# Attention taps from an input turned on the host, with centred weights and moved side work

### What does this kernel compute?

```python
def _layernorm(x, axis=-1, eps=1e-05):
    m = jnp.mean(x, axis=axis, keepdims=True)
    v = jnp.var(x, axis=axis, keepdims=True)
    return (x - m) / jnp.sqrt(v + eps)
...
    w = jnp.einsum('btc,fc->btf', x, w_lin).reshape(B, T, H, K)      # H = 16 heads, K = 31 taps
    w = jax.nn.softmax(w.astype(jnp.float32), axis=-1).astype(x.dtype)
...
    out = jnp.einsum('bhts,bhsr->bhtr', we, xh)                      # we[t, s] = w[t, s - t + 30], else 0
...
    x = x + _layernorm(_L0_attn_ref(_layernorm(x, axis=-1), L0_attn_w_lin), axis=-1)
    x = x + _layernorm(_L0_ffn_ref(_layernorm(x, axis=-1), ...), axis=-1)   # shared MLP + top 2 of 16 experts
```

### What does the change do?

- The host also hands over x turned (`xf_d`, channels on partitions), and SyncE loads it in a stream of its own, three tiles deep. The taps multiply this unnormalised input. The mean over the channels is taken out of the weights instead (`kmean`, a matrix of 1/256, times the weights, subtracted from them), and the factor 1/std is applied as the `scale` of the exponential, now one instruction for each of the two tiles.
- The turns of the normalised input on TensorE and their PSUM tile are gone. The low part is computed on GpSimd out of SBUF, no longer on VectorE. Of the two normalisations in a step one stays on ScalarE, the other goes to GpSimd, both in place in `xt`, which is now four deep.
- The weights are loaded once, as a ring of 32 positions, and doubled when they are split.
- `xbd`, `mask` and `ones` are set in the head, by GpSimd and VectorE, not during the first steps.
- The shared weights are split during the first half's product steps: high parts on ScalarE (steps 2 to 8), low parts on VectorE (steps 16 to 22), no longer on GpSimd.
- The first three or four inputs of the second half are loaded at product step 3 of the first, and SyncE does the taps' part of a mixed step first.
- TensorE's order in a step is: taps of the first tile, turns of the exponentials, taps of the second tile.

```diff
-        wraw = taps_low.put("wraw", [P, CC, 2 * J, HEADS], F32, 0)
         wl = taps_low.put("wl", [P, CC, 2 * J, HEADS], F32R, 0)
         wh = rows.put("wh", [P, CC, 2 * J, HEADS], F32R, 0)
-        xt = rows.put("xt", [P, 2, 2, C], F32, 8192)
-        xn = rows.put("xn", [P, 2, 2, C], F32, 12288)
-        xth = rows.put("xth", [P, 2, 2, C], F32R, 16384)
-        xtl = rows.put("xtl", [P, 2, 2, C], F32R, 20480)
+        xf = rows.put("xf", [P, 3, 2, C], F32, 8192)
+        xtl = rows.put("xtl", [P, 3, 2, C], F32R, 8192)
+        xt = rows.put("xt", [P, 4, 2, C], F32, 14336)
+        xth = rows.put("xth0", [P, 2, C], F32R, 22528), later.put("xth1", [P, 2, C], F32R, 0)
         st = sb("st", [P, 2, 2, 6])
         mv = sb("mv", [P, 2, 2, 2])
-        rstd = sb("rstd", [P, 2, 2])
+        rstd = sb("rstd", [P, 6, 2])
...
+        wraw = yn[:].rearrange("p a b c -> p (a b c)").rearrange("p (c w) -> p c w", c=CC)
+        kmean = xr[:, 0, 0, 0:P]
...
+        def twice(w, c):
+            return w[:, c].rearrange("p (d j) h -> p d (j h)", d=2)
...
+            def load_xf(n):
+                if n > 2:
+                    sp.wait_ge(s["psl_full"], n * 2)
+                sp.dma_start(xf[:, n % 3].rearrange("p u c -> p (u c)"), xf_d[n // NPR, n % NPR]).then_inc(s[f"xf_in{n % 3}"], 16)
+
             def load_x(n):
-                sp.wait_ge(s["xn_ok"], n * 2 + 2)
-                sp.dma_start(xt[:, n % 2], x_blk[n // NPR, :, bass.ds(n % NPR * 2, 2), :]).then_inc(s[f"x_in{n % 2}"], 16)
+                if n > 3:
+                    sp.wait_ge(s[f"xn_out{n % 4}"], n // 4 * 32)
+                sp.dma_start(xt[:, n % 4], x_blk[n // NPR, :, bass.ds(n % NPR * 2, 2), :]).then_inc(s[f"x_in{n % 4}"], 16)
 
             def store_xn(n):
-                sp.wait_ge(s["xn_ok"], n * 2 + 6)
+                sp.wait_ge(s["xn_ok"], n + 1)
+                sp.wait_ge(s["xn1_ok"], n + 1)
                 for u in range(2):
                     sp.dma_start(xn_d[n // NPR * 2 + u, 1:, bass.ds(n % NPR * 2, 2), :],
-                                 xn[64 * u:64 * u + 64, n % 2]).then_inc(s[f"xn_out{n % 2}"], 16)
+                                 xt[64 * u:64 * u + 64, n % 4]).then_inc(s[f"xn_out{n % 4}"], 16)
 
             def load_xs(n):
...
+                if h == 0 and i == 3:
+                    for n in range(NPR, NPR + 3):
+                        load_xf(n)
+                    for n in range(NPR, NPR + 4):
+                        load_x(n)
...
+            nc.gpsimd.memset(xbd[:, 1], 0.0).then_inc(s["places_ok"], 1)
+
+            def places():
+                nc.gpsimd.memset(ones[:], 1.0).then_inc(s["consts"], 1)
+                nc.gpsimd.memset(mask[:], 1.0).then_inc(s["consts"], 1)
+                nc.gpsimd.iota(top.iota[:], pattern=[[-1, E]], base=E, channel_multiplier=0).then_inc(s["consts"], 1)
+                po.wait_ge(s["consts"], 10)
+                po.wait_ge(s["places_ok"], 2)
+                po.wait_ge(s["xn1_ok"], 1)
+                for k in range(HS):
...
+            def low(n):
+                po.wait_ge(s["xth_ok"], n + 1)
+                nc.gpsimd.tensor_tensor(xtl[:, n % 3].rearrange("p u c -> p (u c)"), xf[:, n % 3].rearrange("p u c -> p (u c)"),
+                                        xth[n % 2][:].rearrange("p u c -> p (u c)").bitcast(F32),
+                                        ALU.subtract).then_inc(s["xtl_ok"], 1)
+
+            def normal_second(n):
+                po.wait_ge(s["norm_ok"], n + 1)
+                nc.gpsimd.tensor_scalar(xt[:, n % 4, 1], xt[:, n % 4, 1], rstd[:, n % 6, 1:2], shift[:, n % 2, 1:2],
+                                        ALU.mult, ALU.add).then_inc(s["xn1_ok"], 1)
+
             def taps_step(h, i):
-                at(h, i + 3, scales1)
-                if h == 0:
-                    places(i)
-                if h == 0 and 9 <= i < 13:
-                    part = slice((i - 9) % 2 * FF, (i - 9) % 2 * FF + FF)
-                    po.wait_ge(s["g_hi"], i - 8)
-                    nc.gpsimd.tensor_tensor(gl[:, (i - 9) // 2, part], graw[:, (i - 9) // 2, part],
-                                            gh[:, (i - 9) // 2, part].bitcast(F32), ALU.subtract)
-                if h == 0 and 13 <= i < 16:
-                    po.wait_ge(s["g_hi"], i - 8)
-                    nc.gpsimd.tensor_tensor(dl[:, 2 * i - 26:2 * i - 24], draw[:, 2 * i - 26:2 * i - 24],
-                                            dh[:, 2 * i - 26:2 * i - 24].bitcast(F32), ALU.subtract)
+                if h == 0 and i == -4:
+                    low(0)
+                    scales1(0)
+                    low(1)
+                    normal_second(0)
+                    places()
+                if h == 1 or i > 0:
+                    at(h, i + 1, low)
+                if h == 1 or i > -2:
+                    at(h, i + 2, scales1)
+                    at(h, i + 2, normal_second)
...
-            def low(n):
-                ve.wait_ge(s["xth_ok"], n + 1)
-                nc.vector.tensor_tensor(xtl[:, n % 2].rearrange("p u c -> p (u c)"), psx_pair,
-                                        xth[:, n % 2].rearrange("p u c -> p (u c)").bitcast(F32),
-                                        ALU.subtract).then_inc(s["xtl_ok"], 2)
...
+            def weights_low(k):
+                ve.wait_ge(s["g_hi"], k + 1)
+                whole, high, rest = weight_piece(k)
+                nc.vector.tensor_tensor(rest, whole, high.bitcast(F32), ALU.subtract)
...
-                at(h, i - 1, spread)
-                at(h, i + 1, low)
-                at(h, i + 3, moments)
-                if h == 0 and i == -2:
+                if h == 0 and i == -4:
+                    nc.vector.memset(xbd[:, 0], 0.0).then_inc(s["places_ok"], 1)
+                    moments(0)
+                    ve.wait_ge(s["wm_ok"], 1)
+                    for c in range(CC):
+                        nc.vector.tensor_tensor(wraw[:, c], wraw[:, c], pb[0], ALU.subtract).then_inc(s["w_lo"], 1)
                     for c in range(CC):
                         ve.wait_ge(s["w_hi"], c + 1)
-                        nc.vector.tensor_tensor(wl[:, c], wraw[:, c], wh[:, c].bitcast(F32), ALU.subtract).then_inc(s["w_lo"], 1)
+                        nc.vector.tensor_tensor(twice(wl, c), wraw[:, c, None, :].to_broadcast([P, 2, J * HEADS]),
+                                                twice(wh, c).bitcast(F32), ALU.subtract).then_inc(s["w_lo"], 1)
+                at(h, i - 1, spread)
+                if h == 1 or i > -2:
+                    at(h, i + 2, moments)
 
             def product_step(h, i):
                 at(h, i + 1, masked)
                 at(h, i - 1, divided)
                 at(h, i - 2, moments3)
+                if h == 0 and NCH <= i < NCH + 7:
+                    weights_low(i - NCH)
...
             def weights_high(c):
-                act.wait_ge(s[f"w_in{c}"], 16)
-                nc.scalar.activation(wh[:, c], wraw[:, c], ACT.Copy).then_inc(s["w_hi"], 1)
+                act.wait_ge(s["w_lo"], c + 1)
+                nc.scalar.activation(twice(wh, c), wraw[:, c, None, :].to_broadcast([P, 2, J * HEADS]), ACT.Copy).then_inc(s["w_hi"], 1)
 
             def normal(n):
                 q = n % 2
                 act.wait_ge(s["norm_ok"], n + 1)
+                nc.scalar.activation(xt[:, n % 4, 0], xt[:, n % 4, 0], ACT.Identity,
+                                     scale=rstd[:, n % 6, 0:1], bias=shift[:, q, 0:1]).then_inc(s["xn_ok"], 1)
+
+            def high(n):
+                act.wait_ge(s[f"xf_in{n % 3}"], n // 3 * 16 + 16)
                 if n > 1:
-                    act.wait_ge(s[f"xn_out{q}"], n // 2 * 32)
-                for u in range(2):
-                    nc.scalar.activation(xn[:, q, u], xt[:, q, u], ACT.Identity,
-                                         scale=rstd[:, q, u:u + 1], bias=shift[:, q, u:u + 1]).then_inc(s["xn_ok"], 1)
-
-            def high(n):
-                act.wait_ge(s["psx_full"], n * 2 + 2)
-                nc.scalar.activation(xth[:, n % 2].rearrange("p u c -> p (u c)"), psx_pair, ACT.Copy).then_inc(s["xth_ok"], 1)
+                    act.wait_ge(s["psl_full"], n * 2 + 2)
+                nc.scalar.activation(xth[n % 2][:].rearrange("p u c -> p (u c)"), xf[:, n % 3].rearrange("p u c -> p (u c)"),
+                                     ACT.Copy).then_inc(s["xth_ok"], 1)
+
+            def weights_split(k):
+                whole, high_part, _ = weight_piece(k)
+                nc.scalar.activation(high_part, whole, ACT.Copy).then_inc(s["g_hi"], 1)
 
             def exps(n):
                 act.wait_ge(s["sub_ok"], n * 2 + 6)
-                both = ew[:, n % 2].rearrange("p u g k r -> p (u g k r)")
-                nc.scalar.activation(both, both, ACT.Exp).then_inc(s["exp_ok"], 2)
+                for u in range(2):
+                    one = ew[:, n % 2, u].rearrange("p g k r -> p (g k r)")
```

(167 more changed lines are left out.)

57 lines of the change are left out of this document (26 added, 31 removed).

### Where does the old version spend its time?

How to read it: one execution, slowest core, us unless ns; L and a number is a source line. 1 busy time by engine, 2 the same in 40 slices (tenths; PEclk the granted TensorE clock), 3 DMA queues, 4 the chain that set the end, 5 groups by cost and what they waited for, 6 DMA issues and landing times.

```text
span 1018.1 us, 26583 instructions
## 1 busy us (share of the span) xinstructions
PE 911.0 (89%) x9256; PEld 811.4 (80%) x9256; DVE 825.2 (81%) x2054; ACT 526.8 (52%) x1213; POOL 559.0 (55%) x812
## 2 busy tenths in 40 slices
PE   4997688899767867889999899999999999999995
PEld 3886577788656756778888799999999888888884
DVE  4997999789798967877775588888888679888888
ACT  4893345788234544444444555555555455555552
POOL 3551565622155440058775566666664488786774
PEclk9998898899878879999999999999999999999997
DMA  5632688743268741122230565565567646655654
GB/s 172 191 105 60 178 235 251 232 132 105 69 182 254 221 162 63 52 86 81 69 123 22 115 181 177 174 185 178 172 180 154 195 145 218 212 189 177 196 167 155
DMA packets 155809, 158.16 MB, mean 155 GB/s; under 512 B 52528, under 2 KB 135600, under 8 KB 155696
## 3 DMA queue, kind: packets, MB, share of 16 engines
q1 hardware_dynamic: 120240, 97.19, 31.4%
q0 software_dynamic: 13056, 35.67, 13.1%
q10 hardware_dynamic: 22400, 23.73, 7.5%
HBM read 91.90 MB, written 64.63 MB: 154 GB/s over the span
## 4 chain that ended last, share of the span: by engine, by line
PE 44%; DVE 12%; ACT 4%; issue 1%; DMA 1%; SPq 0%; DVEq 0%; POOL 0%; POOLq 0%; ACTq 0%
PE bank L782 14%; PE bank L1245 11%; PE bank L798 8%; PE bank L1261 5%; PE bank L1230 3%; DVE hf L762 2%; PE bank L1254 1%; PE bank L1131 1%; DVE cx L1491 1%; DVE cff L1443 1%; DVE cff L1448 1%; DVE hl L768 1%; DVE cst L1452 1%; ACT hh L745 1%; ACT cff L752 1%
## 5 line engine op out<-in xcount | busy, mean ns | idle before, releaser
L837 POOL DMA_INDIRECT xg<-yn_scratch,ids x144 | 138.1, 959 | 88.8 <-PE bank L1230 69.8
L1382 POOL DMA_INDIRECT cy<-expert_rows,slots x128 | 141.8, 1107 | 57.2 <-issue 37.0
L782 PE MATMUL bank<-yh,gh 128*128 128x512 f32 x352 | 141.4, 402 | 10.9 <-DVE hf L762 10.9
L782 PE MATMUL bank<-yh,gl 128*128 128x512 f32 x352 | 140.9, 400 | 0.0
L782 PE MATMUL bank<-yl,gh 128*128 128x512 f32 x352 | 140.0, 398 | 0.0
L745 ACT ACTIVATE hh<-hf 128x512 fp32r<-128x512 f32 x96 | 60.8, 633 | 148.0 <-DVE hf L762 148.0
L939 POOL TENSOR_SCALAR in_row<-col,row_f 128x128 fp32r<-128x128 bf16 x128 | 87.7, 701 | 79.1 <-DVE row_f L1053 50.1
L661 PE MATMUL bank<-xbd,am 128*32 128x80 f32 x4096 | 101.4, 263 | 26.4 <-issue 17.0
L661 PEld LDWEIGHTS bank<-xbd,am 128*32 128x32 f32 x4096 | 89.2, 127 | 35.2 <-issue 27.9
L798 PE MATMUL bank<-dh,hh 128*128 128x256 f32 x384 | 108.1, 287 | 2.7 <-DVE hh L768 2.4
L798 PE MATMUL bank<-dl,hh 128*128 128x256 f32 x384 | 106.0, 281 | 0.0
(11 more groups left out here) (185 smaller groups left out, 2617.4 us busy)
## 6 DMA issues: line engine op xcount, KB each, us to landing
expert_rows<-yo SPq DMA_DIRECT2D x144, 128.0 KB
xbd<-xn_scratch SPq DMA_DIRECT2D x128, 72.0 KB, 2.6
xt<-x SPq DMA_DIRECT2D x32, 256.0 KB, 2.9
xn_scratch<-xn SPq DMA_DIRECT2D x64, 128.0 KB, 2.8
xr<-x SPq DMA_DIRECT2D x32, 256.0 KB, 4.2
x_scratch<-x SPq DMA_DIRECT2D x32, 256.0 KB, 4.5
yn_scratch<-yn ACTq DMA_DIRECT2D x32, 256.0 KB, 2.9
ynt_scratch<-ynt ACTq DMA_DIRECT2D x32, 256.0 KB, 3.0
```

The lines of the kernel that those rows point to most:

```text
L782: ins = self.nc.tensor.matmul(self.pb[2 * k + half][:], w[:, c, col:col + P], y[:, n % 2, c, :], start=(j == 0), stop=(j == 5))
L837: return nc.gpsimd.indirect_dma_start(out=to, out_offset=None, in_=yn_d.rearrange("n p c -> (n p) c"), in_offset=bass.IndirectOffsetOnAxis ...
L1382: nc.gpsimd.indirect_dma_start(out=y[:, r, t, j], out_offset=None, in_=yg_d, in_offset=bass.IndirectOffsetOnAxis(ap=slots[:, 2 * unit + t, ...
```

### What were the times without the change?

| | before |
|---|---|
| median of 3 runs | 1016.43 us (1016.27 to 1019.28) |
| the profiled execution | 1019.79 us, span 1018.1 us |
| TensorE busy | 911.0 us, 89% |
| VectorE busy | 825.2 us, 81% |
| GpSimd busy | 559.0 us, 55% |
| ScalarE busy | 526.8 us, 52% |
| mean granted TensorE clock | 0.952 of full |

### What was expected?

The prediction took TensorE, busy 54.80 of 60 us, to set the taps steps. Steps 13, head 4, early loads 1, less 1 for weights' low parts, made 17 us: 999 us, 8 times in 10 between 989 and 1009.

### Did it help?

Run time stayed within half a per cent, down by 0.34%.

| | before | after |
|---|---|---|
| median, 16 runs each | 1016.11 us (1013.97 to 1019.28) | 1012.38 us (1010.63 to 1015.29) |
| the profiled execution | 1019.79 us, span 1018.1 us | 1011.11 us, span 1009.4 us |
| GpSimd busy | 559.0 us | 607.4 us |
| VectorE busy | 825.2 us | 815.5 us |
| mean granted TensorE clock | 0.952 | 0.944 |

The ratio of after to before is 0.9966, with a 95% interval of 0.9956 to 0.9976. The kernel is 3.7 us faster; 17 us had been forecast. The two profiled executions differ by more, 8.7 us, because that of before was 3.7 us over its median and that of after 1.3 us under.

What follows compares the result with a forecast made beforehand.

Steps and rivals of the forecast that it cites:

- TensorE's step in pure taps: Taps phase: without the turns of the normalised input, 0.43 us, one TensorE step goes from 4.12 to about 3.69 us.
- GpSimd can take the low part and a normalisation: Taps phase: GpSimd's work grows from 1.4 us a step without these to 3.3 to 3.6 us, hardly below TensorE.
- The way in which the forecast saw the time end slower: Taps: GpSimd's in-order queue limits at 4.5 us a step, kernel about 1024 us; chance of slower 0.04.
- Head, 4 us gained: Kernel start: taps begin near 10.5 us, not 14.63, behind mean products, subtraction and split of 5 to 6 us.
- 0.4 us for each of 32 steps: Taps of both halves, 16 steps each: the shorter step saves 13 us in all.
- a net zero for early loads and the weights' low parts: Second half's early loads may give 1 us; weights' low parts on VectorE in the mixed stretch take 1 us off.
- The weights' low parts cost 1 us in the mixed stretch: Mixed stretch: they cost VectorE about 5.5 us, but TensorE still sets most of the step, so 1 us off.
- the sum of 17 us: Whole kernel: 13 + 4 + 1 - 1 = 17 us gained, all of it on the path.

### Why was the prediction wrong?

The forecast was 999 us, between 989 and 1009, and faster by over 0.3% with a chance of 0.93. The kernel took 1012.38 us, with a ratio of 0.9966 to before. The direction was right, narrowly: the head, the first half's taps and the pure taps of the second gained 14.2 us, and 9.9 us went again between them. The size was not.

**The main cause of the small gain is a lost step of lead where the two halves are mixed**, that is in the mixed stretch, from the first half's last masked products to the second half's fifth maximum. Before, VectorE's moments and GpSimd's scales ran one taps step ahead of the normalisation that uses them. The change puts all three in the same step. In the mixed stretch, ScalarE's queue then stands up to 4.3 us at the normalisation, three times and 9.8 us in all, and the router's copy and the centring of the product steps wait behind it, until the loop through GpSimd, VectorE, GpSimd and ScalarE takes 8.6 us a step. The stretch grew from 45.5 to 55.4 us and took back all of the 8.9 us that the head and the first half's taps had gained. With the lead put back in these mixed steps alone it took 46.9 us and the kernel 1004.39 us, a ratio of 0.9875 (0.9848 to 0.9901), all else being the changed kernel. That the way goes through ScalarE's queue is shown by the changed kernel with only ScalarE's normalisation one step later in the second half: up to the second half's first maximum the stretch took 25.8 us, as with the whole lead (25.7), for 30.3. Behind that maximum the lost lead costs 3.9 us more, and some 2 us of them, by an estimate from the starts of twelve products (over 4.7 us for 2.6), come from TensorE's clock, which was granted at 0.54 there for 1.00 before, after the idle time. The Trainium skill, PSUM — Partial Sum Buffer, section "Engine vs sequencer instructions", says that the queues of ScalarE, VectorE and GpSimd are strictly first in, first out. The trace agrees: the weight loads of the router's products ran from 176.53 to 178.31 us, and the router's copy, of 0.24 us, started only at 182.37 us, right behind the normalisation.

Point by point:

- **TensorE's step in pure taps falls from about 4.12 to about 3.69 us: right.** It measured 3.67 us. The fifth to 16th maximum of the second half took 40.3 us, 5.3 us less, and 0.4 us for each of eleven steps is 4.4 us.
- **GpSimd can take the low part and a normalisation and stay just below TensorE: right.** It was busy 24.60 us of 30, some 3.0 us a step where 3.3 to 3.6 us had been estimated, and its subtraction took 1.30 us. The way in which the forecast saw the time end slower, GpSimd's work being too long for a step, did not come.
- **Head, 4 us gained: nearly.** The first tap product starts at 11.46 us for 14.63, so 3.2 us. Mean products, subtraction and split took 5.7 us together, within the 5 to 6 us estimated, but the weights were there at 5.74 us and not at 4.67. ScalarE then waited 3.0 us for the fourth turned input, which SyncE had issued late, at 21.08 us. From the start to the first masks the gain was 8.9 us, where 4 us and 16 steps of 0.4 us had made 10.4.
- **0.4 us for each of 32 steps, and a net zero for early loads and the weights' low parts: here the forecast failed.** It priced the mixed steps by TensorE's work ("TensorE still sets most of the step"), though TensorE was busy 38.36 of 45.50 us there before the change, at a granted clock of 0.89, and was not the limit. From the first half's last masks to the second half's first, 6.4 us less was forecast. Measured was 102.2 us for 97.1, 5.1 us more. That is 11.5 of the 13.3 us that the sum of 17 us is over the 3.7 us measured; the head and the first half's taps make 1.5 us, and the two groups of runs vary by more than what is left. The order of operations within one engine, which the diff shows as `i + 3` turned into `i + 2`, has no place in the forecast. The 1 us for the early loads is shown by no run.
- **The weights' low parts cost 1 us in the mixed stretch: about right.** With them moved behind the second half's last taps, that stretch was 1.8 us shorter, but the kernel took 1014.0 us, no less than the 1012.38 us of the changed kernel.

Two other explanations fell: the shared weights' low parts on VectorE and the input's low part on GpSimd, both new in this stretch. With the lead back, both are still there, and the stretch took 46.9 us. And the stretch needs neither to be slow: the kernel before, with its lead taken away in the second half and nothing else changed, took 63.0 us in it and 1058.88 us in all. The size of that is not to be compared, since its taps are made of the normalised input and wait for it themselves.

What stays open: even with the lead back, the mixed stretch took 46.9 us, 1.4 us more than before the change, though TensorE has fewer turns there. All of it lies ahead of the second half's first maximum (25.7 us for 24.3; behind it 21.2 in both). Which wait keeps it from falling below 45.5 us wasn't tried.

### What carries over to other kernels?

When a step is pipelined over several in-order queues, write down for each operation the step in which it runs and the step in which its user runs, before and after. A user in the same step as a producer on another engine makes all that stands behind the user wait, also work of another stage. And price a change stage by stage: a saving on the engine that limits the pure stages may be worth nothing in a stage in which no engine is full, and a lead that costs nothing to lose in the one can cost 8 us in the other. The lead can be chosen for each stage: with moments and scales three steps ahead in the mixed steps and two in the pure ones the kernel took 1004.39 us, with two everywhere 1012.38 us. Three steps in all of the second half gave 1005.83 us, and the intervals of the two ratios overlap, so which of those two is better is not shown.

### What was not expected of the machine?

- Moving one GpSimd operation of 1.3 us behind three others made eleven pure steps go from 40.3 to 66.6 us, 2.4 us a step, though GpSimd was busy 31.0 us there for 30.0. The place in the queue cost more than the operation. TensorE's granted clock was 0.82 there for 1.00, which may be part of the cost; it was not told apart.
- Delaying ScalarE's normalisation by one step helped the mixed stretch (50.2 us for 55.4) and slowed the pure taps behind it (54.6 us for 40.3). SyncE's queue holds the next input's load behind a store that waits for the normalisation, and ScalarE waited 18.4 us there for these loads.
- TensorE's granted clock was lower where TensorE had stood idle for longer: 0.78 of 2.4 GHz in the slow mixed stretch, with TensorE busy 37.86 us of 55.40, 0.86 with the lead back, busy 37.59 of 46.90, and 1.00 in the pure taps behind both, busy 40.30 of 40.30 and 40.34 of 40.70. So a wait costs more than its own length where products follow that run at the lower level.
